# Attention on eight cores: page loads and stores placed behind the transpose of q

## The edit

GpSimd's queue waits in step i (1 to 7) until the transpose of q of tile i - 1 has landed. The load of an `xst` page stands behind this wait, and the loop starts at 1, so page i + 2 is requested in step i, where page i + 3 was. The store of x2 and the load of `xb` follow in the same step as before. Every transfer keeps its size, and VectorE, ScalarE, TensorE and SyncE keep their order.

```diff
                 load_xb(0)
-                for i in range(NT + 2):
-                    if i + 3 < 8:
-                        load_xa(i + 3)
+                for i in range(1, NT + 2):
+                    if i < 8:
+                        e.wait_ge(qtr_in[(i - 1) % 2], 16 * ((i - 1) // 2 + 1))
+                    if i + 2 < 8:
+                        load_xa(i + 2)
                     if i >= 2:
                         store_x2(i - 2)
-                    if 1 <= i < 8:
+                    if i < 8:
                         load_xb(i)
```

## What the kernel has to compute

```python
def causal_linear_attn(q, k, v, bucket_size=64):      # 16 heads of 64
    q = softmax(q * scale); k = elu(k * scale) + 1.0
    k_cumsum = cumsum(bk.sum(axis=-2), axis=-2)        # b*: buckets of 64 rows
    context = cumsum(einsum('bhund,bhune->bhude', bk, bv), axis=2)
    context = context / (k_cumsum[..., None] + EPS)
    context = shift context by one bucket              # the first one is zero
    return einsum('bhund,bhude->bhune', bq, context)

x = x + 0.5 * ffn(layernorm(x))                        # x1 in the kernel
x = x + attn(layernorm(x)) @ Wo.T + bo                 # x2 in the kernel
x = x + 0.5 * ffn(layernorm(x))
```

## Baseline

| | |
|---|---|
| time, median of 3 runs | 2621.04 us (2614.49 to 2963.76) |
| the profiled execution's own time | 2613.74 us |
| its span on the slowest core, core 4 | 2612.2 us |
| spans of all cores | 2604.5 to 2612.2 us, clock 0.999 to 1.000 |
| PE / DVE / ACT / POOL busy | 99% / 53% / 27% / 10% |

### Its profile

The page is one execution under the profiler, slowest core; times in us unless marked ns, Lnnn a source line. Parts: engine busy times, 40 slices in busy tenths (PEclk is TensorE's granted clock), DMA queues, the critical chain, the costliest instruction groups (busy, mean ns, idle before and its releaser), DMA issues.

```text
span 2612.2 us, 40383 instructions; the slowest of 8 cores (2604.5 to 2612.2 us)
## 1 busy us (share of the span) xinstructions
PE 2591.9 (99%) x14474; PEld 1352.3 (52%) x14474; DVE 1383.5 (53%) x1643; ACT 704.1 (27%) x1129; POOL 252.1 (10%) x423
## 2 busy tenths in 40 slices
PE   9999999999999999999999999999999999999999
PEld 4444444444444444444444446767664447676654
DVE  8566666487746673155787433333328333334243
ACT  4544445302511111103555431111110331111110
POOL 0022222200011111001000000000010000000010
PEclk9999999999999999999999999999999999999999
DMA  7574545475067886475543303544577304444493
GB/s 234 137 228 166 172 153 170 138 216 171 25 162 224 228 223 168 104 228 122 126 96 88 97 25 105 145 137 142 144 222 214 133 17 141 142 138 138 141 269 114
DMA packets 217298, 394.61 MB, mean 151 GB/s; under 512 B 72336, under 2 KB 96912, under 8 KB 216336
## 3 DMA queue, kind: packets, MB, share of 16 engines
q1 hardware_dynamic: 172912, 223.17, 31.4%
q0 software_dynamic: 42896, 164.66, 19.6%
q10 hardware_dynamic: 1296, 4.20, 0.4%
HBM read 288.40 MB, written 106.95 MB: 151 GB/s over the span
## 4 chain that ended last, share of the span: by engine, by line
PE 93%; DVE 2%; DMA 2%; issue 2%; ACT 1%; DVEq 0%; SPq 0%; ACTq 0%; POOL 0%; POOLq 0%
PE ps L1141 29%; PE ps L1197 15%; PE ps L1266 15%; PE ps L1164 12%; PE ps L1042 12%; PE ps L1298 6%; PE ps L1095 3%; DMA qtr<-qn 1%; DMA wl<-k2c_scr 1%; DMA xh<-x_in 0%; PE ps L1292 0%; DMA k2c_scr<-k2ob 0%; PE ps L1313 0%; PE ps L1331 0%; DVE qsm L2250 0%
## 5 line engine op out<-in xcount | busy, mean ns | idle before, releaser
L1141 PE MATMUL ps<-act,wl 128*128 128x512 f16 x3584 | 774.3, 379 | 2.6 <-DVE act L1810 2.3
L1141 PEld LDWEIGHTS ps<-act,wl 128*128 128x128 fp8e4 x3584 | 350.4, 98 | 426.4 <-issue 4.4
L1164 PE MATMUL ps<-act,wl 128*128 128x512 f16 x1536 | 334.5, 379 | 0.0
L1164 PEld LDWEIGHTS ps<-act,wl 128*128 128x128 fp8e4 x1536 | 150.3, 98 | 177.8
L1197 PE MATMUL ps<-act,wl 128*128 128x256 f16 x2048 | 241.9, 273 | 0.0
L1266 PE MATMUL ps<-wl,act 128*128 128x512 fp8e4 x1024 | 223.3, 379 | 0.7 <-DMA wl<-k2c_scr 0.7
L1042 PE MATMUL ps<-xnf,d0v 128*128 128x512 f16 x1024 | 221.7, 379 | 0.0
L1197 PEld LDWEIGHTS ps<-act,wl 128*128 128x128 fp8e4 x2048 | 200.4, 98 | 26.6
L1197 PE MATMUL ps<-ex,wl 128*128 128x256 f16 x1536 | 183.4, 273 | 0.0
L1443 ACT ACTIVATE act<-ps,deriv 128x512 f16<-128x512 f32 x192 | 131.4, 687 | 188.8 <-PE ps L1042 188.8
L1266 PE MATMUL ps<-wl,hid 128*128 128x512 fp8e4 x768 | 166.7, 379 | 0.0
(11 more groups left out here) (191 smaller groups left out, 2601.0 us busy)
## 6 DMA issues: line engine op xcount, KB each, us to landing
wl<-k1c_scr SPq DMA_DIRECT2D x304, 256.0 KB, 3.2
wl<-k1e_scr SPq DMA_DIRECT2D x128, 256.0 KB, 2.8
k1c_scr<-wl POOLq DMA_DIRECT2D x112, 256.0 KB, 2.4
wl<-k2c_scr SPq DMA_DIRECT2D x112, 256.0 KB, 6.3
stg<-k SPq DMA_DIRECT2D x64, 256.0 KB, 5.9
bs<-k1c_scr SPq DMA_DIRECT2D x32, 512.0 KB, 7.0
k1e_scr<-bs POOLq DMA_DIRECT2D x64, 256.0 KB, 5.7
hid_scr<-hst POOLq DMA_DIRECT2D x56, 256.0 KB, 3.2
```

The lines of the kernel that those rows point to most:

```text
L1141: m = e.matmul(bank[b], wl1[:, slot(hp, r), c, :], act[:, L1_B[p], c, :], start=(i < 3 and c == 0), stop=(c == 15), skip_group_check=True)
L1164: m = e.matmul(out, wl1[:, slot(hp, r), c, :], act[:, L1_B[p], c, :], start=(c == 0), stop=(c == 15), skip_group_check=True)
```

## A guess before measuring

VectorE's fixed order was taken to set when the nearly full TensorE gets qt in the attention stage. Delays of 31 us, some 4 falling into waits, plus 2 for the clock, gave + 29 us: 2647 us, between 2632 and 2663.

## Measured

Slower: a run takes 1.2% more time than it did.

The changed kernel takes 2649.24 us (median of 4 runs, 2647.54 to 2652.17) against 2618.91 us before: 30 us more, a ratio of 1.012 with a 95% interval of 1.0091 to 1.0148. One of the four runs of the kernel before, 2963.76 us, was disturbed, and the ratio leaves it out: the median of the other three is 2616.78 us, and against it the change costs 32.5 us.

The account below looks back on a forecast made before the run.

Parts of the forecast that it names:

- The stage has little slack: Attention stage: TensorE is busy 15.15 of 16 us behind 1274, so little delay can hide and nothing is won back.
- From qn to qt it would take 10.3 us in steps 1 and 2 and 12.4 in steps 3 to 5: Attention steps 1 to 5: transpose, load, statistics, from step 3 also x2's wait and apply, run in a row before qt.
- 31 were forecast: Attention steps 1 to 5: delays from qn to qt of 2.9, 7.0, 7.6, 6.2 and 7.5 us, in sum 31.
- the 5.5 us assumed: Page load behind the transpose of q: about 5.5 us, between the earlier shortest of 4.9 and median of 6.4.
- Waits of VectorE for TensorE would swallow 4 us: Attention steps 1 and 2: some 4 us of the 31 us delay fall into waits VectorE already has for TensorE.
- The lowered clock costs 2 us: TensorE in the attention stage: gaps of 7 us may lower its clock for a while, adding 2 us.
- The gap of the kernel before that the forecast points to: TensorE's gap that ended near 1226 us, with granted clock 0.86 over 12 us behind it.
- The calmer transposes give at most 8 us: Transposes of q freed from the page load: slow ones give back at most 8 us; with timely loads, 2610 us.
- The landing of 7.06 us that the forecast read: Attention stage before the change: the chain of waits goes 7.06 and 5.81 us through landings of the transpose of q.

## Afterwards

### Why the prediction was right, and which of its terms were off

The prediction was 2647 us; measured were 2649.24 us. The main cause of the loss, 30 us by the medians, is the one it named. In each of steps 1 to 5 the load of a page for the layer norm can now only leave when the transpose of q of the same step has landed, and VectorE, which runs its instructions in a fixed order, must have the statistics of that page before it makes qt, which TensorE needs. The trace after the change has VectorE waiting 33.3 us for these five pages and TensorE 25.6 us for the qt behind them (4.9 us before). Four kernels bound the cause, each with a part of the chain taken out, and each is back at the time before: the load put back ahead of the wait and one step ahead, 2615.78 us; the load behind the same wait, but the page asked for one step ahead, 2615.36 us; the requests in the order of the change without the wait, 2617.90 us; the change with only the statistics moved behind qt, 2616.01 us; all against 2617.21 us for the kernel before on that chip. The loss takes the three together: the wait, the request in the step of its use, and the place of the use ahead of qt.

VectorE does not take qt first while the page is missing: in the trace the transposes of q had landed after 3 to 5 us, and qt still started 10.2 to 12.1 us behind qn, behind the statistics. The Trainium skill states this order in "PSUM — Partial Sum Buffer", section "Engine vs sequencer instructions": the queues of VectorE, ScalarE and GpSimdE are strict FIFO. The trace agrees.

Point by point:

- *The stage has little slack.* Right. The delay of qt grows over steps 1 to 6 as 4.7, 11.6, 15.9, 22.2, 29.8, 30.5 us, and then stays: from the qt of step 6 to the last one it is 156.2 us in both kernels (1307.30 to 1463.5 before, 1337.83 to 1494.0 after). TensorE wins nothing back.
- *From qn to qt it would take 10.3 us in steps 1 and 2 and 12.4 in steps 3 to 5.* Near in sum, off in its parts. Measured were 12.1, 10.2, 10.9, 11.2 and 11.1 us, 28.9 us more than the 26.5 before where 31 were forecast. The load took less than the 5.5 us assumed: 3.4 to 3.6 us in steps 3 to 5 and 4.8 in step 2, each with no other data transfer of the core beside it, and 4.9 in step 1, beside the load of the residual page. The transpose was put at 3.3 us; it landed after 3.0 to 3.1 us, in step 1 after 4.7, and from the end of qn to the issue of the load it was 3.8 to 3.9 us, in step 1 5.4. The median of before, 6.4 us, was that of loads beside other traffic, and too long here.
- *Waits of VectorE for TensorE would swallow 4 us.* Too much: the delay falls behind the sum of the longer intervals by 1.8 us once, in step 3 (4.7 + 6.9 + 6.1 is 17.7, and qt is 15.9 us later).
- *The lowered clock costs 2 us.* Too little. The gap of the kernel before that the forecast points to was 2.7 us long and came once; here the output matmuls were slow in four steps, 2 to 5. In steps 3 to 5 the eight output matmuls behind the gap took 3.54 us where they took 1.83, and VectorE waited 1.2 to 1.4 us for their result. These waits stand in the chain, and the delay at the qt of steps 4, 5 and 6 grows by 1.3, 1.3 and 1.5 us beyond the longer intervals. With the gaps filled in part by matmuls whose result is not used, it was 11.5 us from qt to the end of the next qn in a step at full clock and 12.8 in one at the lowered clock; the attention stage was 3.3 us shorter on average over the cores, and the kernel took 2645.83 us, 1.011 times before (1.009 to 1.013). So the clock costs a few us in all.
- *The calmer transposes give at most 8 us.* They give nothing that can be measured. In the form that keeps this gain and drops the loss (the wait, with the page asked for one step ahead) VectorE's longest wait for the transpose sinks from 4.6 to 2.1 us, and the ratio is 0.9995 (0.9984 to 1.0006). There was little to win: in the kernel before TensorE waited for qt only 4.9 us in the whole program on its slowest core, and 1.2 to 5.5 us over all cores. The landing of 7.06 us that the forecast read was on the slowest core: on cores 1 and 6 the first qt came 2.5 and 4.0 us earlier (1223.0 and 1221.5 against 1225.5 us).

On the slowest core of each profile the measured sum is: 28.9 us of longer intervals, less 1.8 swallowed, plus 4.1 from the clock, less 0.7 that the calmer transpose of step 6 gives, 30.5 us at the qt of step 6. The forecast had 31, 4 and 2, so 29. That its total came so near is in part luck: three of its terms were off by some 2 us each, and the errors in part cancelled. Its start was off too: 2647 less 29 is 2618 us, while the time before that it had at hand was 2621.04.

These 30.5 us are one pair of cores, and close to the 30 us between the medians by chance. The spans of the same two cores differ by 35.3 us; the other 4.8 us arise behind the last qt. There TensorE waits 3.6 us for weights in the changed kernel and 0.7 in the kernel before; what the rest is stays open. Averaged over the eight cores the last qt is 32.3 us later and the span 33.7 us longer, in line with the 32.5 us between 2649.24 and 2616.78 us, the latter the median of the three runs of the kernel before that lie within 7 us of each other. Single terms of 1 us in the account are not settled between cores.

### What to carry to other kernels

Before a load is put behind an event, look where its consumer stands: in an engine's fixed order a late operand delays everything behind it, also work that has nothing to do with it. The same wait cost 30 us when the page was asked for and needed in the same step, and nothing when it was asked for one step ahead or when its use was moved behind the critical instruction. The Trainium skill has a rule for this in "DMA: Bandwidth & Descriptors", section "Rules for kernel authors": issue the DMA early, compute, and wait late. The trace agrees: five waits, 33.3 us together, are what breaking it cost VectorE here. And before transfers are kept apart to make one of them faster, read how long the engine that sets the end waits for it: 4.9 us, in this case, was the whole prize.

### What the runs showed of the hardware

- A 512 KB load from memory landed in 3.4 to 3.6 us in three steps of the changed kernel and in 4.8 us in a fourth, each time with no other data transfer of its core beside it, and in 4.9 to 12.6 us (median 6.4) in the kernel before, with its other transfers. What made the one of 4.8 us longer stays open.
- The granted clock was 0.58 from 1225 to 1237 us of the changed kernel and 0.86 from 1272 to 1296 us, the time from the qt of step 3 to that of step 4, so TensorE fell to 1.2 GHz for part of each; before its fall it had stood idle for qt, for 7.4 us and 5.3 us. With the gaps filled in part, the eight output matmuls ran at the low level behind an idle time of 4.31 us and at 2.4 GHz behind one of 1.58 us. The Trainium skill describes two such levels, 1.2 GHz behind idleness and 2.4 GHz in work ("TensorE: Matmul & The Clock Gate", section "Part 1: The HAM clock gate"); the trace agrees, with 3.60 and 1.90 us for the same eight matmuls.
- The two gaps are no rule for how long is too long. In step 2 of the changed kernel TensorE waited only 1.76 us for qt; the next small matmuls ran at full speed, and the eight output matmuls behind them at the low level:

```profile
1250.01 0.39 PE L1333 MATMUL ps<-qt,cx 128*128 128x64 bf16 x8 [1.76 <-DVE qt L2281]
...
1250.65 3.54 PE L1300 MATMUL ps<-wo,att 128*128 128x512 bf16 x8
```

- A part of the loss from the clock is hidden: in step 3 of the changed kernel the output matmuls are 1.7 us slower (3.54 for 1.83 us), and the way from qt to the end of the next qn is only 1.3 us longer than at full clock.
